# Perceptron weights in one f32 piece instead of two f16 halves, and a new order of work around the start of the product loop

## The chip, the cores and the metric

The kernel runs on one core of a Trainium2 chip. A core has TensorE (PE: matmuls into the eight PSUM banks, with its weight loads beside them as PEld), VectorE (DVE), ScalarE (ACT), GpSimd (POOL) and SyncE (SP, which here only issues DMAs). Each engine works through a queue of its own in the order of the program, and the queues wait for each other at semaphores. The metric is the device time of one execution in microseconds.

## The reference

The input `x` is 16 samples of 128 tokens of 128 features. Four steps follow each other, each adding to `x`:

```
x = x + gated_attention(mixture_of_experts(x, cond))      # L0, two of eight experts per sample
x = x + quantised_ffn(lora(x, cond))                      # L0
x = x + retention(masked_linear(x, cond))                 # L1
x = x + token_moe(perceptron(x, cond))                    # L1
```

The change lies in the last one. The perceptron picks one of eight weight sets per sample: `hidden = silu(up) * gate`, where `up` and `gate` are products of the sample with two 256x128 weights plus biases, and `down` brings `hidden` back to 128 features. The token MoE has 16 experts. Its router normalises each token, multiplies it with a normalised `sim_matrix`, subtracts `sigmoid(gates)`, and makes weights `w` (tokens x 16) by a softmax over the positive logits, or over the best two where none is positive. Then query, key and value are each `sum over e of w[n, e] * (x @ proj[e])`; an attention over blocks of 256 tokens follows, and the output is `sum over e of (w[n, e] * o) @ o_proj[e]`.

## The kernel before, in words

Data lies transposed: features on the 128 partitions, the 2048 tokens in the free dimension, worked on in four chunks of 512 (`c`) or sixteen samples of 128 (`b`). In stages of the mixture of experts, the attention's projections, the feed-forward and the products, an f32 operand is held as two f16 halves: `hi` is the rounded value, `lo` what is left of it. Three f16 matmuls (hi by hi, hi by lo, lo by hi) then stand for one f32 matmul.

**The perceptron** (`mlp_up` L672, `su` L1030, `hid` L1585, `mlp_down` L688, `x5` L1040). For sample b TensorE computes up and gate into PSUM bank 6 or 7 (four 128x128 products), ScalarE applies silu (`su`), VectorE multiplies with the gate (`hid`), TensorE projects down, and every four samples ScalarE moves the result out (`x5`) and squares it for the router. `mlp_up(b)` waits for `hid(b-2)`, which frees its bank. For eight samples, `HALVED = (12, 13, 14, 15, 4, 5, 6, 7)`, up and gate run in halves: the weights come by DMA into `GU`, ScalarE scales and rounds them (`c2_hi`, L946, between and behind the attention's value tiles), GpSimd subtracts (`c2_lo`, L1852), and the chunk of tokens is split too (`x4_hi`, `x4_lo`). The other eight samples use f32 matmuls on the weights as they come.

**The router** (`logits` L698, `router` L1593). `logits(c)` is TensorE's part for chunk c: four products of 16 columns and four of one column (the token's squared norm). `router` is a chain of 38 small dependent VectorE steps; `first` handles chunk 0, `second` chunk 1, `others` chunks 2 and 3 together. The chain is written as a generator, and the code hands out a number of its steps after each larger VectorE operation, so that it fills the gaps. ScalarE's tanh (`router_exp`) stands at the chain's 17th step.

**The weights** of chunk 0 are turned and spread over all partitions: `weights_in_halves` (`w2`), a turn on TensorE (`turn0`), a copy on ScalarE (`wt16`), then `spread_weights(e1)`, a matmul that puts one expert's weights on all partitions in PSUM, for experts 0 to 3. For the others, and for all later chunks, `turn_weights(c)` transposes the weights, ScalarE copies them (`wts0`, `wts`), and SP sends them to DRAM and reads each back onto all partitions (`lay_out`, `spread`).

**The product loop** (L1070, L1753, L807). Step k (64 products, 16 experts by 4 chunks) has on VectorE `weighed(k)`, tokens by one expert's weights, and `lower(k-1)`, the lo half; between them on ScalarE `z_hi`, the hi half; on TensorE, three steps behind (`LAG`), `product(k-3)`: six matmuls of 512 columns (L758, query and key) and twelve of 128 (L766, value). All orders are written out by hand: in step k TensorE first issues a spread, logits or `turn_weights` that stands there, then its product. `TURN` and `SEND` name the steps in which chunk 1's weights, and those of 2 and 3, are turned and sent. Behind the loop's first chunk come the scores, and the output products (L803) with VectorE's `gather` (L1740).

Before the loop, samples 4 to 17 of the perceptron's TensorE queue carry the rest, and VectorE's `hid` is followed by the router's steps:

```
                if b in (7, 11, 16):
                    logits(b // 4 - 1 if b < 16 else 2)
...
                if b >= 6:
                    for _ in range(7):
                        next(first, None)
```

Of the kernel before, what the change touches and what calls it, by code (L numbers as in the profile page):

```python
# [8 lines left out]
F16 = mybir.dt.float16  # L9
# [61 lines left out]
    (("route", 30), ("router", 114), ("rw", 3), ("done", 4)),  # L71
# [41 lines left out]
def program(nc, A, out):  # L113
    with ExitStack() as ctx:
# [52 lines left out]
        BSELW = sb("BSELW", [128, 2, 16])  # L167
# [95 lines left out]
        ROUTED, EXP_IN, WEIGHTS, BIASES = 13, 15, 24, 30  # L263
        PREP = {"bsc": 1, "kr": 2, "aw": 3, "th": 4, "sn": 5, "on3": 11, "bv": 14, "fq": 21}

        ROUTER, EXP_RT, LOGITS_RT = 38, 17, 12
# [53 lines left out]

        HALVED = (12, 13, 14, 15, 4, 5, 6, 7)
        GU = {b: (QT if b < 8 else RC)[:, 512 * (b % 4):512 * (b % 4) + 512] for b in HALVED}
        GU16 = {b: C2W[b][:, 0:512].bitcast(F16).rearrange("p (h n) -> p h n", h=2) for b in HALVED}
        X4H = {c: big(5)[:, 512 * c:512 * c + 512].bitcast(F16).rearrange("p (h n) -> p h n", h=2) for c in (1, 3)}
# [6 lines left out]
        BK_W = (BK[3], BK[4], BK[3], BK[5])  # L331
# [41 lines left out]
        TURN, SEND = {7: (1,), 18: (2, 3)}, {8: (1,), 19: (2, 3)}  # L373
# [7 lines left out]
        def tensor(e):  # L381
# [290 lines left out]
            def mlp_up(b):  # L672
                if b in HALVED:
                    q.wait_ge("c2_lo", HALVED.index(b) + 1)
                    q.wait_ge("x4_lo", b // 8 + 1)
                else:
                    q.wait_ge(f"c2w{b}", 16)
                    q.wait_ge("x4", b // 4 + 1)
                q.wait_ge(*(("hid", 2 * (b - 1)) if b >= 2 else ("x3_lo", 3 + b)))
                for i in range(4):  # L680
                    if b in HALVED:
                        for n, (wp, xp) in enumerate(PASSES):
                            t = e.matmul(BK[6 + b % 2][:, bb_(i)], GU16[b][:, wp, bb_(i)], X4H[b // 4][:, xp, bb_(b % 4)], start=(n == 0), stop=(n == 2))
                    else:
                        t = e.matmul(BK[6 + b % 2][:, bb_(i)], C2W[b][:, bb_(i)], XT[:, bb_(b)], start=True, stop=True)  # L685
                t.then_inc(S("mlp_up"), 1)

            def mlp_down(b):  # L688
                q.wait_ge("hid", 2 * (b + 1))
                q.wait_ge(f"c2w{b}", 32 if b in HALVED else 16)  # L690
# [7 lines left out]
            def logits(c):  # L698
                bank = BK[(0, 2, 3, 3)[c]]
# [10 lines left out]
            def turn_weights(c):  # L710
                q.wait_ge("router", (ROUTER, 2 * ROUTER, 3 * ROUTER, 3 * ROUTER)[c])
                q.wait_ge("x5" if c else "x4", 4)
# [134 lines left out]
        def scalar(e):  # L847
# [98 lines left out]
            def c2_hi(b):  # L946
                q.wait_ge(f"c2w{b}", 32)
                e.activation(GU[b], GU[b], ACT.Copy, scale=WS).then_inc(S("c2_ws"), 1)
                q.wait_ge("c2_ws", HALVED.index(b) + 1)
                e.activation(GU16[b][:, 0, :], GU[b], ACT.Copy).then_inc(S("c2_hi"), 1)  # L950

            for t2 in range(8):
                if t2 >= 4:
                    c2_hi(8 + t2)
# [18 lines left out]
            for o in range(8):  # L973
                wbot(o)
                if o % 2:
                    c2_hi(4 + o // 2)
# [1097 lines left out]
```

## Time and profile before

| | |
|---|---|
| median of 3 runs | 492.33 us (492.05 to 492.48) |
| profiled execution | 492.04 us, of which 490.2 us from its first to its last instruction |
| TensorE busy | 438.0 us, 89% |
| VectorE busy | 410.7 us, 84% |
| ScalarE busy | 244.5 us, 50% |
| GpSimd busy | 63.4 us, 13% |
| mean granted TensorE clock | 0.965 of full speed |

Busy shares are averages over stages. The attention lies between some 120 and 178 us, the quantised feed-forward ends at 247.7, where the masked linear step begins; the perceptron begins at 260.9, and the first product of the loop is at 294.6. A time in the rows counts from the span's start. In a timeline row the bracket gives the idle time of the engine ahead of that instruction, and what ended it. The duration of a matmul holds the way of its last result out of the array, so neighbours overlap: the price of a group is the distance from its start to the next start. A clock of 1.00 is TensorE's 2.4 GHz level, 0.50 its 1.2 GHz level.

### The profile page before, as it was taken

How to read it: one execution, taken by the hardware profiler on the slowest of the kernel's cores; microseconds unless marked ns; L12 is line 12 of the kernel's file. 1: busy time of each engine (PE TensorE's matmuls, PEld its weight loads, DVE VectorE, ACT ScalarE, POOL GpSimd, SP SyncE). 2: the span in 40 equal slices, each digit the busy share in tenths (PEclk: the TensorE clock that was granted, in tenths of full speed). 3: DMA queues.
4: the chain of work that ended last, by engine and by line, in shares of the span. 5: the costliest groups of instructions: out<-in, count | busy, mean ns of one | idle time of the engine just before them, and what ended most of it. 6: DMA issues, size and time to landing. Idle time of an engine off the chain costs nothing.

```text
span 490.2 us, 9719 instructions
## 1 busy us (share of the span) xinstructions
PE 438.0 (89%) x3791; PEld 305.0 (62%) x3791; DVE 410.7 (84%) x919; ACT 244.5 (50%) x446; POOL 63.4 (13%) x77
## 2 busy tenths in 40 slices
PE   8999999998899989400799899989999999999997
PEld 6447998986357854100279886657556665666676
DVE  6997889777796759999876689986898999989786
ACT  5976555473864529896555554337224222423110
POOL 0007000000680604500072000000000000000000
PEclk9999999999998999855999999999999999999999
DMA  8979997951460003403330016545772000000000
GB/s 270 354 299 402 390 378 303 373 221 40 133 173 1 1 0 115 143 0 128 130 98 1 1 26 237 168 179 167 272 257 96 7 12 7 5 7 7 6 7 28
DMA packets 24628, 66.71 MB, mean 136 GB/s; under 512 B 3107, under 2 KB 6566, under 8 KB 24454
## 3 DMA queue, kind: packets, MB, share of 16 engines
q1 hardware_dynamic: 24144, 65.98, 37.4%
q8 instruction: 30, 0.49, 0.4%
q10 hardware_dynamic: 438, 0.11, 0.1%
q14 instruction: 16, 0.13, 0.1%
HBM read 38.68 MB, written 1.18 MB: 81 GB/s over the span
## 4 chain that ended last, share of the span: by engine, by line
PE 25%; DVE 25%; issue 4%; ACT 1%; DVEq 0%
PE bk L758 8%; DVE XT L1740 6%; DVE X L1728 4%; PE bk L766 4%; DVE RA L1768 4%; PE bk L803 3%; PE bk L625 2%; DVE RA L1547 1%; DVE WK L1589 1%; PE bk L778 1%; PE bk L634 1%; PE bk L668 1%; PE bk L685 1%; DVE QS L1455 1%; PE bk L694 1%
## 5 line engine op out<-in xcount | busy, mean ns | idle before, releaser
L758 PE MATMUL bk<-X,RB 128*128 128x512 f16 x384 | 93.3, 379 | 0.7 <-DVE X L1728 0.4
L1061 ACT ACTIVATE X<-RA 128x512 f16<-128x512 f32 x64 | 40.3, 630 | 100.0 <-DVE RA L1768 96.9
L1740 DVE SCALAR_TENSOR_TENSOR XT<-bk,WK,XT 128x128 f32<-128x128 f32 x192 | 67.0, 349 | 5.4 <-issue 0.2
L758 PEld LDWEIGHTS bk<-X,RB 128*128 128x128 f16 x384 | 36.9, 98 | 41.6 <-DVE X L1728 1.6
L766 PEld LDWEIGHTS bk<-RB,X 128*128 128x128 f16 x768 | 48.3, 98 | 15.1
L766 PE MATMUL bk<-RB,X 128*128 128x128 f16 x768 | 53.3, 219 | 0.0
L1728 DVE TENSOR_TENSOR X<-RA,X 128x512 f16<-128x512 f32 x64 | 43.8, 685 | 1.1 <-ACT X L1061 1.1
L899 ACT ACTIVATE WK<-bk 128x512 f32<-128x512 f32 x48 | 28.6, 595 | 27.4 <-PE bk L414 21.9
L803 PE MATMUL bk<-RB,RA 128*128 128x512 f16 x144 | 38.8, 379 | 0.9 <-DVE RA L1785 0.9
L1357 DVE SCALAR_TENSOR_TENSOR RB<-WK,WCOL,bk 128x512 f32<-128x512 f32 x32 | 23.7, 744 | 10.0 <-ACT WK L899 10.0
L414 PE MATMUL bk<-X,RC 128*128 128x128 f16 x480 | 29.7, 219 | 0.0
L1363 DVE TENSOR_TENSOR RB<-RB 128x512 f16<-128x512 f32 x36 | 25.7, 715 | 3.9 <-ACT RB L909 3.7
L414 PEld LDWEIGHTS bk<-X,RC 128*128 128x128 f16 x480 | 27.9, 98 | 0.9
L909 ACT ACTIVATE RB<-RB 128x512 f16<-128x512 f32 x36 | 22.5, 624 | 5.2 <-DVE RB L1357 5.0
L409 PE MATMUL bk<-X,STG 128*128 128x512 f16 x96 | 22.8, 379 | 0.1
L1455 DVE TENSOR_REDUCE QS<-RA 128x1 f32<-128x512 f32 (+2 forms) x28 | 22.4, 837 | 0.1
L588 PE MATMUL bk<-PK1T,QS 128*128 128x128 f32 x5 | 1.9, 383 | 20.8 <-DVE QS L1458 20.8
L1847 POOL TENSOR_SCALAR RA<-RA,ROPE 128x128 f32<-128x128 f32 x16 | 9.4, 590 | 80.7 <-ACT RA L929 80.7
L409 PEld LDWEIGHTS bk<-X,STG 128*128 128x128 f16 x96 | 9.2, 98 | 15.5 <-issue 5.2
L443 PE MATMUL bk<-RB,RC 128*128 128x128 f16 x240 | 16.6, 219 | 2.0 <-DVE RB L1363 2.0
L803 PEld LDWEIGHTS bk<-RB,RA 128*128 128x128 f16 x144 | 12.7, 98 | 7.3 <-DVE RA L1785 1.3
L1866 POOL TENSOR_TENSOR RB<-X,RB 128x1024 f16<-128x1024 f32 x8 | 17.1, 2133 | 0.7
(345 smaller groups left out, 889.5 us busy)
## 6 DMA issues: line engine op xcount, KB each, us to landing
RC<-RA SPq DMA_DIRECT2D x20, 768.0 KB, 5.1
STG<-RA SPq DMA_DIRECT2D x8, 768.0 KB, 5.1
RC<-expert_weights SPq DMA_DIRECT2D x22, 256.0 KB, 6.2
RC<-in_wx SPq DMA_DIRECT2D x7, 768.0 KB, 8.2
X<-in_w SPq DMA_DIRECT2D x8, 512.0 KB, 3.5
RA<-RA SPq DMA_DIRECT2D x4, 768.0 KB, 5.0
STG<-expert_weights SPq DMA_DIRECT2D x12, 256.0 KB, 6.4
QT<-expert_weights SPq DMA_DIRECT2D x8, 256.0 KB, 4.3
```

What stands on the lines that cost most here:

```text
L409: t = e.matmul(bank[:, :], W16[:, o:o + 128], X16[:, xp, cc(a)], start=(n == 0), stop=(n == 2))
L414: t = e.matmul(bank[:, bb_(jj)], w[:, o:o + 128], X16[:, xp, bb_(a)], start=(n == 0), stop=(n == 2))
L758: t = e.matmul(BK[m][:, :], P16[:, wp, wo:wo + 128], ZH[:, n % 4, xp, :], start=(e1 == 0 and i == 0), stop=(e1 == 15 and i == 2))
L766: t = e.matmul(BK[2][:, bb_(b)], ZH[:, n % 4, xp, bb_(b)], P16[:, wp, wo:wo + 128], start=(e1 == 0 and b == 0 and i == 0), stop=(e1 == 15 ...
L803: t = e.matmul(bank_o(n)[:, :], OT16[:, xp, bb_(4 * c + b)], P16[:, wp, 6144 + 512 * g:6656 + 512 * g], start=(i == 0), stop=(i == 2))
L899: e.activation(ge[u % 3], pair(k)[0][:, :], ACT.Gelu_apprx_tanh, scale=1.0 / WS).then_inc(S("gelu"), 1)
L1061: e.activation(ZH[:, r, 0, :], zf[r], ACT.Copy).then_inc(S("z_hi"), 1)
L1357: stt(hf[u % 3], ge[u % 3], w, pair(k)[1][:, :], ALU.mult, ALU.mult).then_inc(S("gated"), 1)
L1363: tt(H16[:, u % 3, 1, :], hf[u % 3], H16[:, u % 3, 0, :], ALU.subtract).then_inc(S("h_lo"), 1)
L1455: return red(dst, src, X_AX, ALU.max, apply_absolute_value=True)
L1728: tt(ZH[:, n % 4, 1, :], zf[n % 4], ZH[:, n % 4, 0, :], ALU.subtract).then_inc(S("zlo"), 1)
L1740: stt(XT[:, bb_(t_)], bank_o(n)[:, bb_(i)], RW[:, t_, e1:e1 + 1], XT[:, bb_(t_)], ALU.mult, ALU.add).then_inc(S("acc"), 1)
```

## The change

The halves of the perceptron's weights go: `HALVED`, `GU`, `GU16`, `X4H`, `c2_hi`, `c2_lo`, `x4_hi`, `x4_lo`, the scaled biases `BSELW` and the factors that belong to them. All sixteen samples use f32 matmuls for up and gate. Each sample's weights come in one DMA, and those of samples 12 to 15 and 4 to 7 are asked for behind the four swaps of the attention. ScalarE makes the feed-forward's `fw_hi` ahead of the two mixing halves; VectorE makes the identity and the mixing's `lo` behind the first `x1`.

The order around the loop's start is new. The first router's steps begin behind hid(5) and end behind hid(10); `logits(0)` stands before `mlp_down(5)`; chunk 0's turn is at b = 12 and 13, and its first two spreads at b = 13; `logits(1)` moves from b = 11 to b = 14, and `logits(2)` and `logits(3)` into loop steps 5 and 7; the second router runs wholly in the loop, and hid(14) and hid(15) stand behind `weighed(0)` and behind `lower(0)`. Six matmuls whose results nobody reads are issued in step 2.

```diff
             def mlp_up(b):
-                if b in HALVED:
-                    q.wait_ge("c2_lo", HALVED.index(b) + 1)
-                    q.wait_ge("x4_lo", b // 8 + 1)
-                else:
-                    q.wait_ge(f"c2w{b}", 16)
-                    q.wait_ge("x4", b // 4 + 1)
+                q.wait_ge(f"c2w{b}", 16)
+                q.wait_ge("x4", b // 4 + 1)
...
-                    if b in HALVED:
-                        for n, (wp, xp) in enumerate(PASSES):
-                            t = e.matmul(BK[6 + b % 2][:, bb_(i)], GU16[b][:, wp, bb_(i)], X4H[b // 4][:, xp, bb_(b % 4)], start=(n == 0), stop=(n == 2))
-                    else:
-                        t = e.matmul(BK[6 + b % 2][:, bb_(i)], C2W[b][:, bb_(i)], XT[:, bb_(b)], start=True, stop=True)
+                    t = e.matmul(BK[6 + b % 2][:, bb_(i)], C2W[b][:, bb_(i)], XT[:, bb_(b)], start=True, stop=True)
...
-                q.wait_ge(*(("z_lo", 4), ("pp", 4), ("wts0", 1), ("wts0", 1))[c])
+                q.wait_ge(*(("z_lo", 4), ("x4", 4), ("router", ROUTER + LOGITS_RT), ("router", ROUTER + LOGITS_RT))[c])
...
                 if b < 16:
                     mlp_up(b)
+                if b == 7:
+                    logits(0)
+                if b == 13:
+                    spread_weights(0)
+                    spread_weights(1)
                 mlp_down(b - 2)
-                if b in (7, 11, 16):
-                    logits(b // 4 - 1 if b < 16 else 2)
-                if b == 13:
+                if b == 12:
...
+                if b == 13:
                     turn_weights(0)
-                if b == 15:
-                    spread_weights(0)
-                    spread_weights(1)
+                if b == 14:
+                    logits(1)
...
-                    q.wait_ge("router", ROUTER + LOGITS_RT)
+                    q.wait_ge("wts0", 1)
...
-                if k == 4:
-                    logits(3)
+                if k == 2:
+                    q.wait_ge("x5", 3)
+                    for _ in range(6):
+                        e.matmul(BK[4][:, :], FW16[:, 0, 0, :], FW16[:, 0, 0:4, :], start=True, stop=True)
+                if k in (5, 7):
+                    logits(2 if k == 5 else 3)
...
-                if k == 2:
+                if k == 6:
                     router_exp(1, 2)
-                if k == 11:
+                if k == 14:
                     router_exp(2, 4)
...
-            for b in range(4, 15):
+            for b in range(4, 14):
                 hid(b)
-                if b >= 6:
+                if 5 <= b < 10:
                     for _ in range(7):
                         next(first, None)
-                if b == 12:
+                if b == 10:
                     for _ in first:
                         pass
                     weights_in_halves()
-                    second = router(1, 2)
-                if b > 12:
-                    for _ in range(8):
-                        next(second, None)
+            second = router(1, 2)
...
-                if k == 0:
-                    hid(15)
                 if 0 < k <= NI:
                     lower(k - 1)
-                if k < 6:
-                    for _ in range(4):
+                if k < 2:
+                    hid(14 + k)
+                elif k < 9:
+                    for _ in range(3 if k == 2 else 6):
                         next(second, None)
                 else:
-                    for _ in range(3 if k < 17 else 9):
+                    for _ in range(4 if k < 17 else 9):
                         next(others, None)
```

Further lines: `TURN, SEND` go from `{7: (1,), 18: (2, 3)}, {8: (1,), 19: (2, 3)}` to `{9: (1,), 18: (2, 3)}, {10: (1,), 19: (2, 3)}`; the second router's logits lie in bank 3 instead of bank 2 and chunk 0's turned weights in bank 2 instead of 3; ScalarE's `wt16` is ahead of su(13) instead of behind su(14); `LOGITS_RT` is 13 instead of 12.

## Rows read from the trace of the kernel before

**Rows 1.** Busy time by stretch: length, PE, PEld, DVE, ACT, POOL, clock, DMA share, GB/s.

```profile
330.00:370.00 40.00, 40.00 (x341) 25.44 (x340) 33.70 (x74) 15.92 (x32) 0.00 (x0) 1.00 0.63 213
291.43:327.93 36.50, 34.59 (x311) 23.11 (x311) 35.05 (x100) 13.82 (x26) 0.00 (x0) 1.00 0.61 204
157.00:158.00 1.00, 1.00 (x6) 1.00 (x6) 0.97 (x2) 0.00 (x0) 0.00 (x0) 0.50 0.00 0
326.00:328.00 2.00, 0.47 (x10) 0.29 (x7) 1.83 (x7) 0.00 (x0) 0.00 (x0) 1.00 0.00 0
```

**Rows 2.** Timeline, TensorE, product loop: start, us, engine, line, operation [idle before].

```profile
294.61 1.47 PE L758 MATMUL bk<-X,RB 128*128 128x512 f16 x6 [0.44 <-DVE X L1728]
...
298.35 1.46 PE L758 MATMUL bk<-X,RB 128*128 128x512 f16 x6
299.64 0.83 PE L766 MATMUL bk<-RB,X 128*128 128x128 f16 x12
300.31 1.46 PE L758 MATMUL bk<-X,RB 128*128 128x512 f16 x6
...
327.99 1.04 PE L714 MATMUL bk<-PK1T,WK 128*16 128x128 f32 x8 [1.53 <-DVE WK L1693]
```

**Rows 3.** Timeline, VectorE, around the loop's first step and at the last router's end.

```profile
287.35 0.15 DVE L1607 TENSOR_SCALAR SM<-bk 128x4 f32<-128x4 f32 x1
...
289.26 0.61 DVE L1589 SCALAR_TENSOR_TENSOR WK<-bk,BSELW,WK 128x128 f32<-128x128 f32 x2 [0.58 <-ACT WK L1037]
...
291.43 0.68 DVE L1768 TENSOR_TENSOR RA<-RA,bk 128x512 f32<-128x512 f32 x1
292.02 0.60 DVE L1589 SCALAR_TENSOR_TENSOR WK<-bk,BSELW,WK 128x128 f32<-128x128 f32 x2
292.54 0.16 DVE L1642 TENSOR_SCALAR SM<-SM 128x4 f32<-128x4 f32 x1
...
327.64 0.29 DVE L1693 TENSOR_TENSOR WK<-WK,SM 128x128 f32<-128x128 f32 x1
```

**Rows 4.** Timeline, TensorE, the attention's third and fourth score groups.

```profile
154.81 3.84 PE L546 MATMUL bk<-RA,X 128*128 128x128 f32 x16 [0.93 <-DVE RA L1439]
```

**Rows 5.** Timeline, ScalarE, the feed-forward weights' hi halves.

```profile
151.63 1.24 ACT L965 ACTIVATE FW<-bk 128x384 f16<-128x384 f32 x3
```

**Rows 6.** Timeline, VectorE, from the identity to the first score tile.

```profile
153.54 0.21 DVE L1430 CAST AW<-PK1T 128x128 f16<-128x128 f32 x1
...
154.08 0.68 DVE L1439 SCALAR_TENSOR_TENSOR RA<-bk,ATT 128x512 f32<-128x512 f32 x1
```

**Rows 7.** Timeline, TensorE, perceptron: f32 up and gate, down, logits(0).

```profile
264.26 1.06 PE L685 MATMUL bk<-XT,PK0T 128*128 128x128 f32 x8
265.15 0.61 PE L694 MATMUL bk<-WK,WEFF 128*128 128x128 f32 x4
265.60 1.06 PE L685 MATMUL bk<-XT,PK0T 128*128 128x128 f32 x8
...
273.11 0.96 PE L704 MATMUL bk<-SM,RA 128*128 128x16 f32 x8
...
274.82 1.14 PE L685 MATMUL bk<-XT,RC 128*128 128x128 f32 x8
275.79 0.61 PE L694 MATMUL bk<-WK,STG 128*128 128x128 f32 x4
```

**Rows 8.** Timeline, VectorE, perceptron: first router step, hid(11), hid(12), weights in halves.

```profile
275.00 0.16 DVE L1607 TENSOR_SCALAR SM<-bk 128x4 f32<-128x4 f32 x1 [1.64 <-PE bk L707]
...
284.57 0.60 DVE L1589 SCALAR_TENSOR_TENSOR WK<-bk,BSEL,WK 128x128 f32<-128x128 f32 x2
...
285.95 0.60 DVE L1589 SCALAR_TENSOR_TENSOR WK<-bk,BSELW,WK 128x128 f32<-128x128 f32 x2
...
286.69 0.22 DVE L1709 SCALAR_TENSOR_TENSOR AW<-WK,AW 128x64 f16<-128x64 f32 x1
```

**Rows 9.** Timeline, ScalarE: the loop's first hi half.

```profile
292.14 0.63 ACT L1061 ACTIVATE X<-RA 128x512 f16<-128x512 f32 x1 [1.47 <-DVE RA L1768]
```

More of the change, by code:

```diff
@@ L70 @@
     (("x_lo", 4), ("xq", 4), ("quant", 12), ("ot_lo", 3)),
-    (("route", 30), ("router", 114), ("rw", 3), ("done", 4)),
+    (("route", 29), ("router", 114), ("rw", 3), ("done", 4)),
     (("chosen", 5), ("l1p", 1), ("relm", 1), ("cos", 32), ("p16", 8)),
@@ L319, in program @@
         X5 = big(4)
[L321 to L324, printed above, removed]
         SU = [WK[:, 0, 256 * i:256 * i + 256] for i in range(3)]
@@ L372, in program @@
         SPREADS = 4
-        TURN, SEND = {7: (1,), 18: (2, 3)}, {8: (1,), 19: (2, 3)}
+        TURN, SEND = {9: (1,), 18: (2, 3)}, {10: (1,), 19: (2, 3)}
         def bank_o(n):
@@ L957, in scalar @@
                 e.activation(VT[:, 2 * t2:2 * t2 + 2, :], BK[t2 % 4][:, :].rearrange("p (t f) -> p t f", t=2), ACT.Silu, scale=1.0 / AS).then_inc(S("v"), 1)
+            for i in range(3):
+                q.wait_ge("fwt", i + 1)
+                rows = BK[4 + i][:, 0:384].rearrange("p (k n) -> p k n", k=3)
+                e.activation(FW16[:, 0, 3 * i:3 * i + 3, :], rows, ACT.Copy, scale=WS).then_inc(S("fw_hi"), 1)
             q.wait_ge("pk2", 16)
@@ L961, in scalar @@
                 e.activation(dst, src, ACT.Copy, scale=scale).then_inc(S("mix_hi"), 1)
-            for i in range(3):
-                q.wait_ge("fwt", i + 1)
-                rows = BK[4 + i][:, 0:384].rearrange("p (k n) -> p k n", k=3)
-                e.activation(FW16[:, 0, 3 * i:3 * i + 3, :], rows, ACT.Copy, scale=WS).then_inc(S("fw_hi"), 1)
             def wbot(o):
@@ L1223, in biases @@
                     yield
-                then(route)
-                ts(BSELW[:, :, :], BSEL[:, 2:4, :], WS, None, ALU.mult).then_inc(route.next(), 1)
                 assert route.n == BIASES
-                yield
             def prep_lora():
@@ L1452, in vector @@
                 stt(XT[:, cc(c)], BK[6 + c % 2][:, :], col("bo"), XT[:, cc(c)], ALU.add, ALU.add).then_inc(S("x1"), 1)
+                if c == 0:
+                    e.tensor_copy(ID16, pk1("ident")).then_inc(S("id16"), 1)
+                    for i, (dst, src, scale, hi) in enumerate(((ATT16[1], ATT[:, 2, :], AWS, ATT16[0]), (WV16[1], pk2("Wv1"), WS, WV16[0]))):
+                        q.wait_ge("mix_hi", i + 1)
+                        stt(dst, src, scale, hi, ALU.mult, ALU.subtract).then_inc(S("mix_lo"), 1)
             def absmax(dst, src):
@@ L1695, in router @@
                 yield
-            def x4_lo(c):
-                q.wait_ge("x4_hi", c // 2 + 1)
-                tt(X4H[c][:, 1, :], XT[:, cc(c)], X4H[c][:, 0, :], ALU.subtract).then_inc(S("x4_lo"), 1)
             for job, n in ((x3_lo, 0), (x3_lo, 1), (x3_lo, 2), (z_lo, 0), (x3_lo, 3), (z_lo, 1), (pp, 0), (z_lo, 2), (pp, 1), (x4, 0), (z_lo, 3),
-                           (pp, 2), (x4, 1), (hid, 0), (x4_lo, 1), (pp, 3), (hid, 1), (x4, 2), (hid, 2), (hid, 3), (x4, 3), (x4_lo, 3)):
+                           (pp, 2), (x4, 1), (hid, 0), (pp, 3), (hid, 1), (x4, 2), (hid, 2), (hid, 3), (x4, 3)):
                 job(n)
@@ L1911, in sync @@
                 fetch(u)
-            def chosen(b):
-                w = A["w1"][bass.ds(row[b, 0], 128), :]
-                if b in HALVED:
-                    e.dma_start(GU[b], w[:, 0:512]).then_inc(S(f"c2w{b}"), 16)
-                    e.dma_start(C2W[b][:, 512:768], w[:, 512:768]).then_inc(S(f"c2w{b}"), 16)
-                else:
-                    e.dma_start(C2W[b], w).then_inc(S(f"c2w{b}"), 16)
-            q.wait_ge("down", UNITS)
-            for b in HALVED[0:4]:
-                chosen(b)
             for c in range(4):
@@ L1933, in halve, with chosen @@
                 e.dma_start(XF[:, 1024 * (i % 2):1024 * (i % 2) + 1024], A["w2"][:, 1024 * i:1024 * i + 1024]).then_inc(S(f"w2_{i % 2}"), 16)
-            q.wait_ge("xn", 4)
-            for b in HALVED[4:8]:
+            def chosen(b):
+                e.dma_start(C2W[b], A["w1"][bass.ds(row[b, 0], 128), :]).then_inc(S(f"c2w{b}"), 16)
+            q.wait_ge("down", UNITS)
+            for b in (12, 13, 14, 15, 4, 5, 6, 7):
                 chosen(b)
```

48 lines of the change are left out of this document (13 added, 35 removed).

## The prediction

> **What bounds the kernel now.** I read the profile from the end backwards. The windows come first: from 330 us on TensorE is busy for 40.00 of 40 us [rows 1], so whatever delays TensorE there arrives at the end undiminished. Then TensorE's timeline in the product loop: from the first product at 294.61 one product follows the other without a gap (six 512-column matmuls in 1.29 us, twelve of 128 in 0.67 us, 1.96 us from 298.35 to 300.31), up to one hole, 1.53 us before `turn_weights` of the last two chunks at 327.99 [rows 2]. The row names who ends that hole: VectorE's L1693, the last step of the last router. So I turn to VectorE: from the first `weighed` at 291.43 to the end of L1693 at 327.93 it is busy for 35.05 of 36.50 us, and what is left are the gaps between dependent small steps [rows 1, 3]. The loop up to its eighteenth step has therefore two clocks, TensorE's products and VectorE's queue (`weighed`, `lower`, two routers), and VectorE's ends last, by 1.53 us. The reader is to see that the whole change is decided by when VectorE gets through that queue, and that nothing behind 328 us can give a delay back.
>
> **Halves removed, before the perceptron.** ScalarE loses sixteen 512-wide activations between and behind the value tiles, GpSimd eight subtractions, VectorE one small multiply, SP eight weight transfers (sixteen become eight), and these transfers move behind the swaps on SP's queue. Most of it lies beside TensorE's matmuls and I price it at nothing; its cover is TensorE's own queue, and the weights, asked for in the attention, are not read before the perceptron. If that cover failed, a late weight would show as a DMA that up(4) waits for. One piece shows: TensorE stood 0.93 us before the third score group, waiting for VectorE's L1439 [rows 4]. That VectorE instruction started at 154.08, behind three feed-forward conversions that waited for ScalarE's L965 at 151.63 [rows 5], and behind the identity and two mixing halves that ran from 153.54 [rows 6]. With the ScalarE conversions gone and L965 ahead of the mixing copies, and those three small VectorE operations (0.54 us) moved behind the first `x1`, where VectorE idles, L1439 starts more than 0.93 us sooner. The hole closes: **-0.93**. Below it, -1.3, if the half-speed stretch that follows it (157 to 158 in [rows 1]) goes too; that stretch is a few us of which only a part waits for TensorE's clock, and 0.4 is my estimate of what it gives back. Above it 0, if the hole stays.
>
> **Perceptron, the matmuls.** Up and gate of eight samples go from twelve f16 to four f32 matmuls. The twelve cost 0.67 [rows 2]. Four in f32 cost 0.89 with the weights in the constants' tiles and 0.97 in RC (264.26 to 265.15, 274.82 to 275.79); a down projection costs 0.45 and a group of logits 1.71 [rows 7]. I take 0.97. The Trainium skill (FP8 and Floating Point Precision, TensorE Precision Notes) states that a true f32 matmul is four passes through the array. By that rule four passes against three make 0.89 of the 0.67, an estimate, and the three f32 groups on the path below would cost 0.24 less; the RC rows are slower than this, so I keep them.
>
> **Perceptron, the walk.** Now the order. The first router begins behind sample 5 instead of 6, but it waits for `logits(0)`, which TensorE still issues at b = 7. Four groups of f32 there cost 0.9 more, `logits(0)` moved ahead of one down projection 0.45 less, and VectorE's two `x4_lo` are gone; I leave its start at 275.00. Six router steps later stood hid(7), and hid(11) at 284.57 [rows 8]. Now the same places are taken by hid(6) and hid(10): the same steps, one sample behind. Four last steps end at 285.95, the two halves of the weights (0.44) at 286.39. Then, each from a row:
> - hid(11) 0.60: 286.99; up(13) 0.97: 287.97. The turn of the weights and their copy fit beside it.
> - the two spreads, now here, 0.45 (estimate, two of the 512-column matmuls); down(11) 0.45; `turn_weights(0)`, taken as four matmuls like those, 0.45: 289.32
> - up(14) 0.97, down(12) 0.45, `logits(1)`, now here, 1.71, up(15) 0.97: 293.42, and 0.17 until its last result is out: 293.59
> - ScalarE's su(15), two small pieces, taken as long as z_hi, and behind it z_hi(0), 0.63 each [rows 9]: 294.85
> - VectorE's lower(0), 0.68: 295.53, and hid(15), which now stands behind it in the queue, 0.60: 296.13
> - down(15) 0.45, and the third spread, 0.33 with its way out: **296.91**, where weighed(2) can start.
>
> Until there VectorE mostly waits; before, it had the second router's first fifteen steps as filling for this time.
>
> **The loop, VectorE's side.** What must it do from weighed(2) to the last router's end? The 36.50 from above, less weighed(0), weighed(1) and lower(0), which are done (1.80, at 0.60 each from start to start: 291.43 to 292.02), less hid(15) (0.52, from 292.02 to 292.54), plus the fifteen steps of the second router that ran before 291.43. These are the time from 287.35 to 291.43, 4.08, less hid(14) and the wait before it (0.52 and 0.58): 2.98 [rows 3]. Sum 37.16. It ends at 296.91 + 37.16 = 334.07 where it ended at 327.93: **+6.14**. Other grouping of the same steps (six a loop step, then four) doesn't change the number of steps.
>
> **The loop, TensorE's side.** weighed(2) and the third and fourth spread are out at 297.1; the six unread products (1.29, as the six in [rows 2]) end at 298.4, then product 0, which was at 294.61. To the turn it has 15 products (29.45), logits(2) and logits(3) (3.42) and one turn (0.45): 331.7, up to 332.5 if logits(2) waits for the thirteenth step of the second router, which its new wait asks for. So TensorE waits some 2 us at the turn, and the unread products, the later `TURN` of chunk 1 and the new places of `router_exp` are hidden there; without this cover they are in the +3.7 to +4.5 that TensorE's side alone makes. `weighed(4)` waits for a transfer that starts with `wts0`; that copy is 1 to 2 us later and the use of it as well, so nothing is added.
>
> **Sum.** -0.93 + 6.14 = +5.2. The profiled execution took 492.04 (span 490.2, 1.8 around it), so 497.2; the median of the three is 0.29 above it: **497.5**.
>
> **Rivals.**
> - *TensorE's side is the bound.* If VectorE catches up (fewer gaps between small steps, an earlier start), +3.7 to +4.5 less 0.9 to 1.3 remains: 494.7 to 495.9. For it: the two sides are only 1.5 to 2.3 apart in my walk. Against: VectorE's was the later one already [rows 2]. 0.18.
> - *The clock falls.* The perceptron's new holes (before up(8), before down(15), at the turn) are each like the one at 154, behind which the granted clock was 0.50, the 1.2 GHz level, from 157 to 158; but behind the 1.53 at 326 to 328 it stayed at 1.00 [rows 1, 4]. At the lower level a 1.96 product takes 3.9, so a stretch like the one at 157 adds some 1.5, two of them 3: 499 to 500.6. The Trainium skill (TensorE: Matmul & The Clock Gate, HAM oscillation) warns that bursts of matmuls with waits between them fall back to the lower clock; here one hole agrees and one does not. 0.16.
> - *Faster.* The point is z_hi(0). weighed(0) itself can run right behind hid(13), at about 289.2, against 291.43. Were product 0 to follow it as closely as before, the loop would start 2.3 sooner, 3.2 with the attention's hole: 489.1. It decides whether ScalarE gets to z_hi(0) before su(15); before, z_hi(0) waited 1.47 for VectorE, not for a sample [rows 9]. Against: ScalarE's queue has su(15) ahead of it, and up(15) is behind `logits(1)`. 0.07.
> - *No change*: the delay sinks into the 1.53 hole and the attention's gain, 492 to 493. Against: a delay four times as long. 0.04.
>
> **The numbers.** The likeliest, VectorE's sum, has 0.55, and 496 to 499 as its own range. With TensorE's side and the falling clock the range is 494.6 to 500.6. A difference of 0.2% (1 us) is about what a measurement of this kernel can tell from none: faster 0.07, within it 0.04, slower 0.89.
>
> **What would show it.** Right: logits(0) is followed by a hole of 1 to 2 us before up(8); hid(15) starts behind lower(0), near 295; product 0 starts 3 to 4 us later than 294.61 (less 0.9 for the attention); TensorE waits again for L1693 before the turn, near 333; the rest behind it is shifted unchanged; no hole before the third score group. Wrong: a product 0 before 294, or a turn without a wait, or a loop in which TensorE has no holes and ends sooner.

## The result, and the profile after

The changed kernel takes 498.4 us (median of 21 runs, 496.5 to 500.2) against 492.3 for the kernel before (22 runs): a ratio of **1.0105, 95% interval 1.0085 to 1.0126**, slower. The forecast was 497.5 with a range of 494.6 to 500.6. Its profiled execution took 497.54 us, span 495.7; TensorE was busy for 442.7 us, VectorE for 410.2, ScalarE for 234.6 and GpSimd for 53.5, at a mean granted clock of 0.962. The changed kernel's executions differ with that clock: six with a mean of 0.965 or 0.966 took 496.5 to 497.4 us, the other seventeen, at 0.959 to 0.962, took 497.4 to 500.2; one execution of experiment 4, at 0.55 and 777.7 us, is counted nowhere.

The page's row of the granted clock, in 40 equal slices:

```profile
PEclk9999999999999999655999899999999999999999
```

The 655 is the quantised feed-forward (198 to 236 us), which the kernel before has too. Its 8 in the slice of the attention (147 to 159 us) is gone, and an 8 in the perceptron's (273 to 285) is new. The windows, with the columns of [rows 1], show the stages in question:

```profile
157.00:158.00 1.00, 1.00 (x11) 1.00 (x11) 0.93 (x2) 0.00 (x0) 0.00 (x0) 1.00 0.00 0
276.00:278.00 2.00, 2.00 (x11) 2.00 (x11) 1.83 (x10) 0.34 (x2) 0.00 (x0) 0.50 0.00 0
296.00:298.00 2.00, 2.00 (x6) 0.68 (x5) 1.90 (x8) 1.52 (x3) 0.00 (x0) 0.50 0.90 302
294.89:333.34 38.45, 36.69 (x313) 23.71 (x312) 35.82 (x109) 12.24 (x24) 0.00 (x0) 0.96 0.50 176
336.00:376.00 40.00, 40.00 (x337) 25.28 (x335) 33.57 (x74) 15.94 (x32) 0.00 (x0) 1.00 0.63 213
```

The attention's slow microsecond of [rows 1] is gone (1.00 for 0.50), two new falls of the clock stand at 276 and at 296, the second across two slices, so that the row above does not show it, and behind 336 TensorE is as full as it was. TensorE's timeline:

```profile
149.70 7.30 PE L540 MATMUL bk<-RA,X 128*128 128x128 f32 x32
156.82 3.75 PE L561 MATMUL bk<-RA,WK 128*128 128x128 f32 x32
160.41 1.77 PE L546 MATMUL bk<-RB 128*128 128x256 f32 x6
168.56 7.13 PE L569 MATMUL bk<-RA,PK0T 128*128 128x512 f32 x16 [0.34 <-DVE RA L1419]
...
274.23 1.46 PE L671 MATMUL bk<-XT,RC 128*128 128x128 f32 x8 [1.32 <-DVE WK L1565]
...
293.82 0.71 PE L679 MATMUL bk<-WK,RC 128*128 128x128 f32 x4 [1.58 <-DVE WK L1565]
294.46 0.60 PE L707 MATMUL bk<-AW,FW 32*128 32x512 f16 x2
295.00 2.43 PE L801 MATMUL bk<-FW 128*128 128x512 f16 x6
297.23 2.22 PE L746 MATMUL bk<-X,RB 128*128 128x512 f16 x6
...
333.40 1.04 PE L699 MATMUL bk<-PK1T,WK 128*16 128x128 f32 x8 [1.82 <-DVE WK L1669]
```

The four score groups follow each other without the hole of [rows 4]; there are two holes of over 1 us in the perceptron, before up(8) and before down(15); the six unread products took 2.23 us to the next start instead of 1.29; and the hole before the last turn ends at VectorE's last router step as before [rows 2], at 333.40 for 327.99. VectorE's timeline, around the loop's start, in its steps 10 and 11 and at the end of that router:

```profile
272.39 0.16 DVE L1583 TENSOR_SCALAR SM<-bk 128x4 f32<-128x4 f32 x1 [3.09 <-PE bk L692]
...
292.56 0.69 DVE L1697 TENSOR_TENSOR X<-RA,X 128x512 f16<-128x512 f32 x1 [2.08 <-ACT X L1042]
293.17 0.60 DVE L1565 SCALAR_TENSOR_TENSOR WK<-bk,BSEL,WK 128x128 f32<-128x128 f32 x2
294.89 0.69 DVE L1737 TENSOR_TENSOR RA<-RA,bk 128x512 f32<-128x512 f32 x1 [1.12 <-PE bk L707]
...
314.21 0.69 DVE L1697 TENSOR_TENSOR X<-RA,X 128x512 f16<-128x512 f32 x1 [0.18 <-ACT X L1042]
316.62 0.69 DVE L1697 TENSOR_TENSOR X<-RA,X 128x512 f16<-128x512 f32 x1 [0.43 <-ACT X L1042]
...
333.05 0.29 DVE L1669 TENSOR_TENSOR WK<-WK,SM 128x128 f32<-128x128 f32 x1
```

Here lower(0) waits 2.08 us for z_hi(0), hid(15) follows it, and weighed(2) starts at 294.89. From there to the end of the last router (333.34) VectorE needs 38.45 us. The 0.18 and 0.43 are new: VectorE, which should set the pace, waits for ScalarE's z_hi, which reuses a buffer only once TensorE has read it.

**The account.** Ahead of the perceptron 2.24 us came back (the projection behind the attention starts at 168.56; before, the same row was this one):

```profile
170.80 7.13 PE L575 MATMUL bk<-RA,PK0T 128*128 128x512 f32 x16 [0.39 <-DVE RA L1448]
```

The last router ends 5.41 us later (333.34 against 327.93), so the perceptron and the loop's first part lost 7.65. Behind the turn everything is shifted as it was. Of the 2.24 some 0.36 stand already at the first score group (149.70 for 150.06); its place lay between 149.92 and 150.47 in the four kernels with halves and between 149.52 and 150.34 in the ten without. These ranges overlap, so whether the 0.36 belongs to the change stays open; 1.88 is the attention's. Starts in different kernels are therefore compared from that group where a few tenths matter.

### The profile page after: what moved, and what is told of

The parts are those of the page before. It is cut to its first block, busy times and chain, and to the rows that moved or that the text cites. A ratio compares the mean times of both kernels' runs of the same rounds, so it can differ in the third digit from the quotient of the medians.

```text
span 495.7 us, 9612 instructions
## 1 busy us (share of the span) xinstructions
PE 442.7 (89%) x3765; PEld 308.3 (62%) x3765; DVE 410.2 (83%) x916; ACT 234.6 (47%) x428; POOL 53.5 (11%) x69
## 4 chain that ended last, share of the span: by engine, by line
PE 31%; DVE 20%; issue 4%; ACT 1%; ACTq 0%
PE bk L746 10%; DVE XT L1709 6%; PE bk L754 5%; DVE X L1697 3%; PE bk L791 3%; PE bk L671 2%; DVE RA L1737 2%; PE bk L619 2%; DVE RA L1523 1%; PE bk L679 1%; PE bk L766 1%; PE bk L628 1%; PE bk L662 1%; DVE QS L1431 1%; DVE WK L1565 1%
## 5 line engine op out<-in xcount | busy, mean ns | idle before, releaser
L1828 POOL TENSOR_SCALAR RB<-X 128x1024 f16<-128x1024 f32 x8 | 8.4, 1044 | 87.0 <-DMA X<-in_w 43.5
L1018 ACT ACTIVATE WK<-bk,BSEL 128x128 f32<-128x128 f32 x32 | 9.8, 362 | 16.3 <-PE bk L671 16.3
```

## The experiments

All ratios are to the kernel before, timed on the same chip, with 95% intervals; its median was 492.3 to 492.8 us beside them. No run has the number 11.

| kernel | median, us | ratio |
|---|---|---|
| the change | 498.4 | 1.0105 (1.0085 to 1.0126) |
| 1: without the new order | 491.0 | 0.9968 (0.9951 to 0.9985) |
| 2: the new order alone | 498.9 | 1.0121 (1.0095 to 1.0147) |
| 3: no unread products | 497.1 | 1.0097 (1.0067 to 1.0127) |
| 4: logits(1) earlier | 496.4 | 1.0076 (1.0048 to 1.0105) |
| 5: as 4, second router before the loop | 495.6 | 1.0046 (1.0016 to 1.0077) |
| 6: before, with the attention's moves alone | 491.0 | 0.9951 (0.9917 to 0.9984) |
| 7: as 1, turn and copy one step later | 493.9 | 1.0010 (0.9982 to 1.0037) |
| 8: z_hi(0) ahead of su(15) | 496.4 | 1.0070 (1.0040 to 1.0099) |
| 9: unread products in the holes | 499.8 | 1.0132 (1.0080 to 1.0183) |
| 10: as 1, turn one step later, copy not | 490.7 | 0.9963 (0.9943 to 0.9983) |
| 12: as 5, last router from step 7 | 495.7 | 1.0051 (1.0034 to 1.0069) |
| 13: as 6, with the turn of 10 | 490.6 | 0.9957 (0.9942 to 0.9972) |

The theory at the outset: the new order costs the time, through VectorE's queue in the loop; the f32 matmuls cost next to nothing. The rival: the f32 matmuls.

### Which part costs: 1 and 2

Experiment 1 is the changed kernel with the old order around the loop's start:

```diff
-                if b == 7:
-                    logits(0)
...
+                if b in (7, 11, 16):
+                    logits(b // 4 - 1 if b < 16 else 2)
```

and so on through spreads, turns, `hid`, routers and `router_exp`. Experiment 2 does the reverse: the halves and the attention as before, the new order in.

> The changed kernel with the order of before around the loop's start: the halves are gone, the attention's small moves stay, but the routers, the logits, the turn, the spreads and hid(14), hid(15) stand where they stood. Theory A (the order costs the time, the f32 matmuls next to none): the attention gives its 2.2 us, the perceptron's longer f32 groups take back 0 to 1.2 of them, the last step of the last router ends 1 to 2 us before its 327.93; 490.2 to 491.5 us, a ratio of 0.996 to 0.998 to the kernel before. Rival B (the f32 matmuls of eight samples, four passes for three, are what makes the perceptron late): the loop starts late here too, 495 to 498 us, ratio 1.006 to 1.012.

> The kernel before, halves and attention as they were, with the new order around the loop's start alone (routers, logits, turn, spreads, hid(14) and hid(15), the six unread products). Theory A (the order costs the time): nothing is gained in the attention, and the last router's last step ends 6 to 8 us later than 327.93; 498 to 500.5 us, ratio 1.012 to 1.017. Rival B (the f32 matmuls cost it): 492 to 493.5 us, ratio 1.000 to 1.003.

Both as theory A says. Of experiment 1, TensorE:

```profile
292.42 1.47 PE L743 MATMUL bk<-X,RB 128*128 128x512 f16 x6 [0.31 <-DVE X L1692]
...
325.76 1.04 PE L699 MATMUL bk<-PK1T,WK 128*16 128x128 f32 x8 [1.50 <-DVE WK L1661]
```

Product 0 and the turn come 2.19 and 2.23 us sooner than in [rows 2], with the same hole before the turn (1.50 for 1.53). Counted from the first score group (149.52) that is 1.65 and 1.69, against 1.92 that the attention gave there: eight samples in f32 cost 0.2 to 0.3 us on the path. Of experiment 2:

```profile
334.89 1.04 PE L714 MATMUL bk<-PK1T,WK 128*16 128x128 f32 x8 [1.81 <-DVE WK L1701]
```

The turn comes 6.90 us later than before. The two effects, -0.3% and +1.2%, add up to the change within their intervals.

### What the attention's gain is: 6

The kernel before, and in it only:

```diff
+            for i in range(3):
+                q.wait_ge("fwt", i + 1)
...
             q.wait_ge("pk2", 16)
...
-            for i in range(3):
-                q.wait_ge("fwt", i + 1)
...
-            e.tensor_copy(ID16, pk1("ident")).then_inc(S("id16"), 1)
...
+                if c == 0:
+                    e.tensor_copy(ID16, pk1("ident")).then_inc(S("id16"), 1)
...
```

> The kernel before with the attention's two small moves alone: ScalarE makes the feed-forward's hi halves ahead of the two mixing halves, VectorE makes the identity and the mixing's lo behind the first x1; the perceptron's halves and the old order stay. The changed kernel's attention gave 2.2 us, of which 0.93 is the hole before the third score group, some 0.9 the lower clock behind it, and 0.36 was there already before the first score group. Theory A (the moves and the removed scaling are both needed, since ScalarE's hi halves of samples 12 to 15 stand between the value tiles ahead of them): the moves alone free 0.5 to 0.6 us of VectorE, the hole shrinks to 0.3 to 0.5, ratio 0.998 to 1.000. Rival B (the moves alone close it): no hole, clock 1.00 from 155 to 160 us, 490.3 to 490.8 us, ratio 0.996 to 0.997.

The time and the clock (1.00 from 155 to 160 us) are rival B's; the hole is theory A's. TensorE's rows show no idle time any more:

```profile
150.47 7.65 PE L546 MATMUL bk<-RA,X 128*128 128x128 f32 x32
157.95 3.75 PE L567 MATMUL bk<-RA,WK 128*128 128x128 f32 x32
161.53 1.77 PE L552 MATMUL bk<-RB 128*128 128x256 f32 x6
```

But the weight loads (PEld) of the third score group, which waited 1.21 us for VectorE in the kernel before, still wait 0.27; first before, then here:

```profile
154.81 3.55 PEld L546 LDWEIGHTS bk<-RA,X 128*128 128x128 f32 x16 [1.21 <-DVE RA L1439]
```

```profile
154.29 3.55 PEld L546 LDWEIGHTS bk<-RA,X 128*128 128x128 f32 x16 [0.27 <-DVE RA L1435]
```

In the changed kernel they do not wait. VectorE's feed-forward conversions, which stand ahead of L1435, start 1.69 us behind the first score group here (152.16) and 1.12 in the changed kernel (150.82): here ScalarE still carries all the scalings, and the conversions wait for it. The kernel before:

```profile
150.06 3.83 PE L546 MATMUL bk<-RA,X 128*128 128x128 f32 x16
...
158.47 4.29 PE L567 MATMUL bk<-RA,WK 128*128 128x128 f32 x32
162.59 1.77 PE L552 MATMUL bk<-RB 128*128 128x256 f32 x6
```

From start to start the four score groups take 8.41 us before, 7.48 here and 7.12 in the changed kernel; the stretch behind them, to L552, takes 4.12, 3.58 and 3.59. So of the change's 1.82 us (12.53 to 10.71), 1.29 is the wait, of which TensorE's row showed 0.93 as idle, and 0.53 is the clock that had fallen behind it. The sixteen weight loads above take 3.55 in both rows, at 0.81 to 0.50 from 155 to 158 us before and at 1.00 here, so the clock's part lies behind them. The moves alone give 1.47 (11.06); the last 0.36 goes with the scalings. Two moved pieces of code make the kernel before faster without the change: by the medians 491.0 against 492.7 beside it, by the ratio 0.2% to 0.8%.

### The loop's start and its clock: 4, 8, 3 and 9

Experiments 4 and 8 each take one step out of the walk that led to weighed(2); 3 leaves the unread products out; 9 puts unread products where TensorE stood still.

```diff
# 4
-                if b == 14:
+                if b == 11:
                     logits(1)
# 8: on ScalarE, z_hi with a semaphore of its own
+                if b == 15:
+                    z_hi(0)
...
                 if b == 16:
-                    z_hi(0)
                     z_hi(1)
# 3 and 9
-                if k == 2:
-                    q.wait_ge("x5", 3)
-                    for _ in range(6):
-                        e.matmul(BK[4][:, :], FW16[:, 0, 0, :], FW16[:, 0, 0:4, :], start=True, stop=True)
# 9, ahead of mlp_up(8) and of mlp_down(15)
+                if b in (8, 17):
+                    q.wait_ge("sel", 16)
+                    q.wait_ge(*(("pp", 4) if b == 8 else ("x5", 3)))
+                    for _ in range(6):
+                        e.matmul(BK[2 if b == 8 else 4][:, :], FW16[:, 0, 0, :], FW16[:, 0, 0:4, :], start=True, stop=True)
                 if b < 16:
                     mlp_up(b)
```

> The changed kernel with logits(1) back behind down(9), ahead of down(10)'s successor as before the change, instead of between up(14) and up(15). Theory A (the walk through up(13), up(14), logits(1), up(15), su(15), z_hi(0), lower(0), hid(15), down(15) sets the start of the loop): 1.71 us leave that walk, less what hid(11) is then later; weighed(2) starts at 293.2 to 294.2 instead of 294.89, and 496.4 to 497.8 us, ratio 1.008 to 1.011. Rival B (the start is set by the first router's chain and the turn of the weights): weighed(2) stays at 294.9, the time at 498.4.

> The changed kernel with ScalarE's z_hi(0) ahead of su(15) instead of behind it (z_hi has a semaphore of its own for that). Theory A (the walk up(15), su(15), z_hi(0), lower(0), hid(15), down(15), third spread sets the start of the loop's VectorE side): z_hi(0) runs at once behind weighed(0), lower(0) leaves the walk, weighed(2) starts 0.9 to 1.3 us sooner than 294.89, and so does the end; 497.0 to 497.6 us, ratio 1.007 to 1.009. Rival B (the loop is bound by TensorE's products): no change, 498.4, ratio 1.0105.

> The changed kernel without the six unread products ahead of the first product; nothing of the output depends on them. Theory A (VectorE's queue sets the end of the loop's first part): the first product starts 1.3 to 2.2 us sooner than 297.23, the hole before the last turn grows, and the last router's last step ends at most 0.8 us sooner; 497 to 498.4 us, ratio 1.009 to 1.012. Rival B (TensorE's queue sets it): the whole 1.3 to 2.2 us come off, 495.5 to 496.5. Rival C (they keep the clock up): the granted clock from 298 us on falls below the 0.90 that it had, and the time rises by over 0.5 us.

> The changed kernel with unread products put into TensorE's two long holes: six ahead of up(8), where it stood 1.32 us, and the six of loop step 2 moved ahead of down(15), where it stood 1.58 us. Theory A (the holes bring the lower clock, 0.50 to 0.93 of full speed from 274 to 280 us and 0.50 to 0.84 from 294 to 300, and this makes the loop's first part 1.3 to 2 us longer): the clock stays at 1.00 in both places, VectorE takes 37.2 to 37.5 us from weighed(2) to the last router's end instead of 38.45, and 496.2 to 497.2 us, ratio 1.0055 to 1.008. Rival B (the clock there is beside the path): 498.4 or more, since the six new ones may delay up(8) by up to 0.2.

One window for each, from the start of weighed(2) to the end of the last router; first 4, then 8:

```profile
294.35:331.81 37.46, 35.21 (x313) 23.35 (x312) 35.47 (x109) 12.24 (x24) 0.00 (x0) 1.00 0.58 194
```

```profile
293.79:331.28 37.49, 35.22 (x313) 23.34 (x312) 35.50 (x109) 12.24 (x24) 0.00 (x0) 1.00 0.56 190
```

then 3, and 9:

```profile
295.83:335.01 39.18, 35.56 (x307) 23.65 (x306) 35.87 (x109) 12.25 (x24) 0.00 (x0) 0.96 0.50 171
```

```profile
295.00:334.14 39.14, 35.58 (x307) 23.49 (x306) 35.91 (x109) 12.24 (x24) 0.00 (x0) 0.96 0.50 171
```

Experiments 4 and 8 start weighed(2) 0.54 and 1.10 us sooner than the changed kernel (294.89), 0.77 and 0.99 counted from the first score group, and 4 agrees with theory A in the time, though it starts 0.15 later than the latest that A gave; 8 gained 2.0 us where 0.8 to 1.4 was expected. Their intervals overlap the change's, so it is the traces that show the gain. What neither expectation had: with the clock at 1.00 VectorE's stretch is 37.46 and 37.49 long, and 38.45 in the changed kernel, for the same instructions. About 1.0 us of the changed kernel's profiled execution is TensorE at its lower clock in the first products, which VectorE meets as waits for z_hi. This part is not the new order's alone: the profiled executions of 6 and 10, in the old order, have the lower clock at product 0 as well, those of 1 and 7 do not.

In experiment 9 my theory fell. The clock stayed at 1.00 where the products were put in, and the time did not fall: 499.8 us, with an interval that holds the change's ratio. weighed(2) starts at 295.00, 0.11 later than in the changed kernel: the lower clock from 274 to 280 had cost the start nothing. Experiments 5 and 12, which have the same code up to there, say the same: from the first router's first step to weighed(2) both take 21.40 us (273.48 to 294.88 and 272.47 to 293.87), 5 at a clock of 1.00 and 12 at 0.53 and 0.62 from 274 to 278. (In 3 the fall there was longer, 273 to 281, and its start is 0.9 later.) And the hole went elsewhere. TensorE in 9, and then in 3:

```profile
301.01 1.06 PE L689 MATMUL bk<-SM,RA 128*128 128x16 f32 x8 [1.79 <-DVE WK L1603]
```

```profile
301.93 1.04 PE L689 MATMUL bk<-SM,RA 128*128 128x16 f32 x8 [1.88 <-DVE WK L1598]
303.70 2.23 PE L746 MATMUL bk<-X,RB 128*128 128x512 f16 x6
```

Both 9 and 3 issue product 0 sooner (295.11 and 295.95 for 297.23), and then `logits(2)` waits for the second router's thirteenth step; behind that hole the products run at the lower clock (1.46 becomes 2.23 in 3). The six unread products in step 2 delay TensorE by about what it would wait there anyway, so leaving them out gained nothing that can be measured; in 3's profiled execution, which took 499.4 us where four of its six took 496.8 to 497.2, the last router even ended later (335.01). That is theory A's time for 3, and rival C's falling clock is seen as well, behind the hole and not for want of those products.

### The second router back before the loop: 5 and 12

```diff
# 5, on VectorE, in experiment 4's kernel; router_exp(1, 2) back to k == 2
                     weights_in_halves()
-            second = router(1, 2)
+                    second = router(1, 2)
+                if b > 11:
+                    for _ in range(8):
+                        next(second, None)
# 12, in 5
-                elif k < 9:
+                elif k < 7:
...
-                    for _ in range(4 if k < 17 else 9):
+                    for _ in range(3 if k < 17 else 9):
```

> The fourth experiment's kernel (logits(1) back at the eleventh sample), and in it the second router's first steps handed out again before the loop, eight behind hid(12) and eight behind hid(13), with its tanh back in loop step 2; everything else of the new order stays. There VectorE stood 0.78, 1.25, 1.66, 0.29 and 1.12 us waiting. Theory A (the loop's first part ends when VectorE is through its queue, and 2.98 us of it are the router steps that the new order moved into the loop): the last router's end comes 1.8 to 3.0 us sooner than the 331.8 of the fourth experiment, at most as far as TensorE's own side allows (its hole before the last turn was 1.80); 493.4 to 494.6 us, ratio 1.0015 to 1.004. Rival B (TensorE's own side, products and logits, sets it): the hole shrinks and the time stays at 496.4, ratio 1.0076.

> The preceding kernel, with the second router's steps handed out before the loop, and in it the last router's begun in loop step 7 instead of 9, three a step instead of four. There VectorE, ahead of its queue's old place, had no router step left in steps 7 and 8 and stood 1.23, 0.19 and 0.43 us behind ScalarE's z_hi, that is behind TensorE's products; the last router still ended at 331.64 and TensorE still stood 1.82 before the turn. Theory A (the time freed before the loop was lost because the next steps were not offered until step 9): the waits near 310 us go, the last router ends 1.2 to 1.8 us sooner, counted from weighed(2), the hole before the turn shrinks to at most 0.7; 493.7 to 494.6 us, ratio 1.002 to 1.004. Rival B (VectorE is held by TensorE's products in any case): the waits stay, 495.5, ratio 1.0046.

In 5 the median fell by 0.9 us, between the two theories and within the intervals, with TensorE's hole before the turn still 1.82. From weighed(2) to the last router's end VectorE took 36.76 us (294.88 to 331.64) instead of 37.46, though fifteen of its steps were already done. The rest turned into a wait, as VectorE had no router step left in steps 7 and 8:

```profile
310.55 0.69 DVE L1700 TENSOR_TENSOR X<-RA,X 128x512 f16<-128x512 f32 x1 [1.23 <-ACT X L1042]
```

Offering the last router's steps two loop steps earlier (12) did not lower the time: 495.7, as its rival has it. The trace does not show why, as its execution differs from 5's in the clock too: 0.65 and 0.50 from 294 to 298, and 1.00 in 5. The wait near 310 is gone, and VectorE waits for `logits(3)`, which TensorE issues in step 7; first TensorE's product 0, then that wait:

```profile
295.95 2.48 PE L746 MATMUL bk<-X,RB 128*128 128x512 f16 x6
```

```profile
308.52 0.17 DVE L1583 TENSOR_SCALAR SM<-bk 128x8 f32<-128x8 f32 x1 [2.01 <-PE bk L692]
```

Product 0 starts 2.08 us behind weighed(2) here and 1.41 in 5, and its wide six take 2.31 to the next start for 1.30, so `logits(3)` is 1.68 later than in 5, counted from weighed(2). Most of the 2.01 is therefore the clock of this execution. That the places of the second router, of logits(2) and logits(3) and of the last router hold each other is argued from 5's waits for z_hi, and not shown by 12. What remains between 12 and experiment 1 (495.7 and 491.0) was not taken apart further; of it, product 0 starts 3.3 us later in 12 (295.95 against 292.42, less 0.27 between their first score groups).

### A faster kernel: 7, 10 and 13

The hole before the last turn is in every kernel so far. In 7 the turn and ScalarE's copy stand one loop step later, in 10 only the turn; 13 is 10's line in experiment 6's kernel.

```diff
-        TURN, SEND = {7: (1,), 18: (2, 3)}, {8: (1,), 19: (2, 3)}
+        TURN, SEND = {7: (1,), 19: (2, 3)}, {8: (1,), 20: (2, 3)}    # 7
+        TURN, SEND = {7: (1,), 19: (2, 3)}, {8: (1,), 19: (2, 3)}    # 10, 13
```

> The kernel without the halves in the old order (that is, the first experiment's), and in it the turn of the last two chunks' weights one loop step later, behind a product that needs nothing of it. Theory A (the 1.50 us that TensorE stood before that turn were its wait for VectorE alone, and a product of 1.96 us now covers it): the hole goes, everything behind it ends 1.5 us sooner, 489.2 to 489.8 us, ratio 0.993 to 0.9945. Rival B (VectorE, 1.5 us behind at that place, is met again at the next thing that TensorE needs from it): the time stays at 491.0, ratio 0.997.

> The first experiment's kernel with the turn of the last two chunks' weights one loop step later, as in the seventh, but with ScalarE's copy of them in the same step, ahead of the softmax, instead of one step later, behind it. In the seventh the copies ran at 333.97, behind the softmax, and the transposes of the tokens, which need the same bank, waited 2.01 us for them. Theory A (that place in ScalarE's queue is what took the gain and more): the copies run near 328.6, no hole of 2 us at the transposes, 1.50 less some 0.5 (the first product of the second chunk's wait for ScalarE's copy of the query) is gained on the first experiment's 491.0; 489.8 to 490.4 us, ratio 0.994 to 0.9955. Rival B (the product behind which the turn now stands takes nothing off, as VectorE sets the pace): 491, ratio 0.997.

> The kernel before with its halves and its old order, with the attention's two small moves of the sixth experiment and the later turn and copy of the tenth: both gains without the change. Theory A (the two add up, as they lie in different stages): 0.3 us under the sixth's 491.0 or more, 489.6 to 490.7 us, ratio 0.993 to 0.996. Rival B (the f32 matmuls of the tenth are needed for its gain): 491, ratio 0.996 to 0.998.

In 7 both theories missed: 2.9 us slower than experiment 1. TensorE's hole at the turn is gone and a larger one follows:

```profile
326.45 1.04 PE L699 MATMUL bk<-PK1T,WK 128*16 128x128 f32 x8
328.02 1.46 PE L743 MATMUL bk<-X,RB 128*128 128x512 f16 x6 [0.54 <-ACT RA L1093]
...
335.07 0.97 PE L780 MATMUL bk<-PK1T,XT 128*128 128x128 f32 x4 [2.01 <-ACT RA L1080]
335.84 2.77 PE L743 MATMUL bk<-X,RB 128*128 128x512 f16 x6
```

The copy (L1080) now stood behind the softmax on ScalarE, and the transposes of L780 need its bank; the product after the hole again ran at the lower clock. With the copy ahead of the softmax (10) that hole is gone and the kernel is 0.37% faster than before the change (490.7 us). It is 0.3 us under experiment 1, less than the 0.6 to 1.2 expected and within the intervals; so theory A's mechanism is seen in the trace and its gain is not established. 10's profiled execution also had the lower clock (0.69 and 0.50 from 292 to 296) where that of 1 had 1.00, and product 0 took 2.53 to the next start for 1.30, about as much as the closed hole was worth:

```profile
293.10 2.74 PE L743 MATMUL bk<-X,RB 128*128 128x512 f16 x6 [0.32 <-DVE X L1692]
```

13, without any of the change's f32 matmuls, takes 490.6. That 1, 6, 10 and 13 beat both kernels is shown; among them the intervals tell no order, so whether the two gains of 13 add up stays open.

## Why the prediction was right, and where not

The mechanism was the forecast's: the turn waits for L1669, hid(15) stands behind lower(0), TensorE meets VectorE again at the end of the last router, the rest is shifted, and the total is 0.9 us off. That it came so close is luck: the total hides two terms that are 1.3 us (the attention) and 1.5 us (the perceptron and the loop) off, with opposite signs.

- **The attention: -2.24 where I took -0.93** and allowed -1.3 at most; -1.88 without the 0.36 of its start. The hole closed as said, but the wait was worth 1.29: the 0.93 in the row's bracket counts only from where the last result was out, and the weight loads had stood 1.21. The clock behind it gave 0.53, not the 0.4 that I bounded it with. And the cause is divided: by experiment 6 the two moves make 1.47 of the 1.82 with ScalarE's scalings left in, and the missing scalings the rest.
- **The f32 groups.** I took 0.97 from the rows in RC. The three on the path, up(13), up(14) and up(15), take 1.06, 0.89 and 0.98 from start to start, 2.93 in sum where I had 2.91:

```profile
284.58 1.13 PE L671 MATMUL bk<-XT,RC 128*128 128x128 f32 x8
285.64 0.60 PE L707 MATMUL bk<-AW,FW 32*128 32x512 f16 x2
...
287.16 1.06 PE L671 MATMUL bk<-XT,RC 128*128 128x128 f32 x8
288.05 0.61 PE L679 MATMUL bk<-WK,RC 128*128 128x128 f32 x4
...
290.20 1.14 PE L671 MATMUL bk<-XT,RC 128*128 128x128 f32 x8
291.18 1.06 PE L679 MATMUL bk<-WK,RC 128*128 128x128 f32 x8
```

 By the Trainium skill's four passes (FP8 and Floating Point Precision, TensorE Precision Notes) a group takes four thirds of the twelve f16 matmuls' 0.67, that is 0.89, an estimate. up(14) agrees with it; the other two are longer, and why is not shown. On the time it makes little (experiment 1).
- **The walk to weighed(2)** held: 296.91 less the attention's 2.24 is 294.67; it was 294.89. The router began 0.37 sooner than the walk has it (272.39 against 272.76), so the steps behind it took 0.6 more than summed. That what stood in the walk is the path is shown by 4 and 8, each sooner when a step is taken out.
- **VectorE's queue: 37.16 was taken, 38.45 measured.** At full clock it is 37.46 to 37.49, so the sum of steps was 0.3 short, and 1.0 is the falling clock of this execution.
- **TensorE's side** (3.7 to 4.5) was the lesser one, as said: without the unread products nothing was gained. It came later than summed, though: TensorE reached the turn at 331.58, where 331.7 to 332.5 less the attention's 2.24 make 329.5 to 330.3. The lower clock has most of this, as the unread products took 2.23 for 1.29 and product 0's wide six 2.05 for 1.29. And I treated the two sides as two sums of which the later one counts. They meet on the way, at logits(2) and at every fourth buffer of z; in experiment 5 some three microseconds off VectorE's sum made its stretch 0.70 shorter (37.46 to 36.76, both at full clock in the loop).
- **The clock's rival** (0.16) happened in part, beside the likeliest case rather than in its place: two falls, of which the one in the perceptron cost the start nothing (9) and the one in the loop about 1.0. I had priced two at 3. The likeliest case had no fall in it, and its 497.5 lies between the two kinds of execution: the six of the highest mean clock take 496.6 in the middle, 0.9 below it, and the median of all is 0.9 above.
- **Faster** failed where I put the point: z_hi(0) came behind su(15), at 291.90. Experiment 8 moves it, gains 1.0 us at the start, and the kernel stays slower than before: product 0 is then still behind hid(15), down(15) and the third spread, so that point alone would not have decided it.

## What to carry to other kernels

When a chain of small steps is moved into a loop because it "fills gaps", count what the engine does there already; before the loop it ran in time in which VectorE waited anyway. Two engines that share a ring of four buffers don't have two separate sums: read where they meet, and move one step at a time. A hole in TensorE can cost more than its row shows: in the attention the row had 0.93 us, the wait cost 1.29 and the lower clock behind it 0.53. Shortening it at its cause gave most of this back; filling holes with unread products moved one to the next wait.

## What was not expected of the hardware

The same hole did not always bring the clock down. Before up(8) it was 1.32 us in the changed kernel, where the granted clock then was 0.50 from 276 to 278, and 1.32 in experiment 4, where it stayed at 1.00:

```profile
274.80 1.13 PE L671 MATMUL bk<-XT,RC 128*128 128x128 f32 x8 [1.32 <-DVE WK L1565]
```

The windows of experiment 4 and of experiment 13's profiled execution, in which the lower level lasted from 292 to 306 us:

```profile
274.00:280.00 6.00, 4.51 (x36) 4.21 (x36) 5.42 (x28) 2.79 (x9) 0.00 (x0) 1.00 0.00 0
```

```profile
292.00:306.00 14.00, 14.00 (x62) 8.62 (x62) 11.39 (x33) 4.84 (x11) 0.00 (x0) 0.51 0.67 219
```

That execution of 13 took 495.1 us, its other six 490.1 to 491.4: one long fall costs some 4.5 us. In it TensorE had no hole of over 0.5 us from 264 us to the fall. The Trainium skill (TensorE: Matmul & The Clock Gate, HAM oscillation) describes bursts that fall back to the lower clock behind waits for data; the traces of both kernels agree, with holes of 0.93, 1.32 and 1.58 us ahead of the falls in the attention, at up(8) and at the loop's start. But experiment 4 shows a hole of 1.32 without a fall, and in 6 and 10 the clock fell at product 0 behind holes of 0.43 and 0.32. What decides it stays open here.
